# Input sections of a state-space layer as pumped steps of the scan before them

## The chip, the cores and the metric

One Trainium2 chip, all 8 of its cores; each core computes one of 8 batch rows, with the same program and no exchange between cores. The metric is the device time of the slowest core in microseconds. One execution of the kernel was also taken by the hardware profiler.

## What is computed

An adaLN layer on x of 4096 tokens by 1024 features per core: a Mamba-like mixer, then a quantized FFN, each behind a modulated layer norm.

```python
mod = (silu(c) @ wmod).reshape(8, 6, 1, -1)      # sa, ca, ga, sb, cb, gb
h = layernorm(x) * (1 + ca) + sa                  # T2
xn = layernorm(h) * ln_gamma + ln_beta
u, res = split(xn @ W_in + b_in)                  # 1024 -> 2 x 2048
u = silu(causal_conv4(u) + conv_b)
dt, B, C = split(u @ W_x)                         # 64, 16, 16
delta = softplus(dt @ W_dt + b_dt)
hs = exp(delta * A) * hs_prev + delta * u * B     # per token, 2048 x 16 states
y = sum_n(hs * C) + u * D
attn = (y * silu(res)) @ W_out + b_out + h
x = x + ga * attn
h = layernorm(x) * (1 + cb) + sb
x = x + gb * (q_linear(relu(q(q_linear(q(h), w1))), w2))   # 1024 -> 4096 -> 1024
```

## The kernel before

Everything is kept transposed: features on the 128 partitions, tokens along the row. The 4096 tokens are cut into 8 sections of 512 (`SEC`) and 4 super-sections of 1024 (`SS`). Three kinds of work run over them.

`phase_a1(s)` makes the inputs of the scan for a section. In two halves of 256 tokens it loads x (`r_x`, one buffer), does both layer norms through `layernorm_stats` (squares on VectorE, sums by matmuls with a column of ones into `PS_W[0]` and `[1]`, mean and variance on VectorE, Ln and Exp on ScalarE, two broadcasts through the ScalarE DMA queue into `r_rep`) and leaves `b_xn`. Then come 8 waves: two slices of `W_in` are loaded (`r_wsl`, two buffers), 32 matmuls fill the four banks `PS_W`, and the banks are evicted. In waves 0 to 3 (the u waves) each bank is copied by ScalarE to `r_uraw`, a halo of 3 columns is set in front (L738), VectorE does four convolution steps (L743 to L761) and ScalarE the Silu into `b_su` (L769). In waves 4 to 7 (the res waves) ScalarE does the Silu of the bank (L775) into one of three `r_small`, and POOL's queue stores it to `sres_hbm`. At the end `b_su` is stored by four POOL DMAs, and 16 matmuls with `W_x` give dt, B and C.

`phase_a2(ssec)` is the scan of a super-section. It runs over 8 blocks of two groups of 128 channels; in a block over 16 states and 2 groups, 32 iterations. An iteration has dA = exp(delta * A) on ScalarE (L907), and on VectorE `bt` = delta * u * B (L912), the scan instruction (L917), a copy of the last state (L921) and the product with C (L925); TensorE adds the product into `PS_Y` with two identity matmuls (L930). Every second state, two 512 KB broadcasts `r_Brep` and `r_Crep` are issued by ScalarE's DMA queue.

`phase_a3_ffn(s)` holds the output projection, the layer norm and the FFN of a section, with the four banks `PS_W`. It is a generator: it yields after every 16 matmuls, after every wave's eviction, after every second tile of its LN. `prep_weight` casts or quantizes a weight from HBM to HBM in pieces of 128 x 256; it yields after two pieces.

Generators wait in the list `pend`. `pump(1)` advances the first of them by one step: what it emits up to its next `yield` goes onto the engines' queues there and then. Each engine runs its queue strictly in the order in which instructions were emitted, and waits on semaphores that `Ctx.op` derives from readers and writers of each buffer. `phase_a2` pumps once per iteration, right behind the two identity matmuls, 256 times in all. `phase_a1` pumps once per m-tile, 32 times. `drain()` empties the list.

So the order is: preparation of the modulation and of `W_in`; `phase_a1(0)` to `(3)`, in which 128 pumps bring 126 of the 160 steps of the other three weights; `phase_a2(0)` with the remaining 34; `phase_a1(4)` and `(5)` by themselves; `phase_a2(1)` with `phase_a3_ffn(0)` and `(1)` pumped in; `phase_a1(6)` and `(7)`; `phase_a2(2)` with two FFN sections; `phase_a2(3)` with two; and the last two FFN sections alone. A `phase_a3_ffn` has 73 yields, so that two of them end in the 148th of the 256 pumps.

Of the kernel before, what the change touches and what calls it, by code (L numbers as in the profile page):

```python
# [185 lines left out]
def build_program(taps=False):  # L186
# [460 lines left out]
    def phase_a1(s):  # L647
        t0 = s * SEC
        for hq in range(2):
            tq = t0 + hq * QC  # L650
            xb = r_x.get()
            qi = tq // QC
            dma_sp(xb, xT4[0:128, qi * (FT * QC):(qi + 1) * (FT * QC)])
            if taps:
                dma_sp(taps_out["tap_x"].rearrange("(ft p) t -> p ft t", p=128)[:, :, tq:tq + QC],
                       xb.ap[:].rearrange("p (ft t) -> p ft t", t=QC), reads=(xb,))
            xbf = r_xbf.get()
            dve(lambda e, xb=xb, xbf=xbf: e.tensor_copy(xbf.ap[:], xb.ap[:]),  # L658
                reads=(xb,), writes=(xbf,))
            sq = r_xbf.get()  # L660
            mu1 = r_rep.get()
            rr1 = r_rep.get()
            layernorm_stats(xbf, lambda k: k * QC, FT, QC, sq, mu1, rr1)
            for ft in range(FT):
                d1 = r_small.get()
                dve(lambda e, ft=ft, d1=d1, xb=xb, mu1=mu1: e.tensor_tensor(
                    d1.ap[:, 0:QC], xb.ap[:, ft * QC:(ft + 1) * QC],
                    mu1.ap[:, 0:QC], OP.subtract), reads=(xb, mu1), writes=(d1,))
                d2 = r_small.get()
                dve(lambda e, d1=d1, d2=d2, rr1=rr1: e.tensor_tensor(  # L670
                    d2.ap[:, 0:QC], d1.ap[:, 0:QC], rr1.ap[:, 0:QC], OP.mult),
                    reads=(d1, rr1), writes=(d2,))
                act(lambda e, ft=ft, hq=hq, d2=d2: e.activation(
                    b_t2.ap[:, ft * SEC + hq * QC:ft * SEC + (hq + 1) * QC],
                    d2.ap[:, 0:QC], AF.Identity,
                    scale=c_ca1.ap[:, ft:ft + 1], bias=c_sa.ap[:, ft:ft + 1]),
                    reads=(d2, c_ca1, c_sa), writes=(b_t2,))
            sq2 = r_xbf.get()
            mu2 = r_rep.get()
            rr2 = r_rep.get()  # L680
            layernorm_stats(b_t2, lambda k: k * SEC + hq * QC, FT, QC, sq2, mu2, rr2)
            for ft in range(FT):
                e1 = r_small.get()
                dve(lambda e, ft=ft, hq=hq, e1=e1, mu2=mu2: e.tensor_tensor(
                    e1.ap[:, 0:QC],
                    b_t2.ap[:, ft * SEC + hq * QC:ft * SEC + (hq + 1) * QC],
                    mu2.ap[:, 0:QC], OP.subtract), reads=(b_t2, mu2), writes=(e1,))
                e2 = r_small.get()
                dve(lambda e, e1=e1, e2=e2, rr2=rr2: e.tensor_tensor(
                    e2.ap[:, 0:QC], e1.ap[:, 0:QC], rr2.ap[:, 0:QC], OP.mult),  # L690
                    reads=(e1, rr2), writes=(e2,))
                act(lambda e, ft=ft, hq=hq, e2=e2: e.activation(
                    b_xn.ap[:, ft * SEC + hq * QC:ft * SEC + (hq + 1) * QC],
                    e2.ap[:, 0:QC], AF.Identity,
                    scale=c_gam.ap[:, ft:ft + 1], bias=c_bet.ap[:, ft:ft + 1]),
                    reads=(e2, c_gam, c_bet), writes=(b_xn,))
        dma_gp(t2_hbm.rearrange("(ft p) t -> p ft t", p=128)[:, :, t0:t0 + SEC],
               b_t2.ap[:].rearrange("p (ft t) -> p ft t", t=SEC), reads=(b_t2,),
               writes=(trk[("t2", s)],))
# [7 lines left out]
        for wave in range(8):  # L707
# [20 lines left out]
            for mi in range(4):  # L728
                m = wave * 4 + mi
                bank = PS_W[mi]  # L730
                if m < G:
                    g = m
                    ub = r_uraw.get()
                    act(lambda e, g=g, bank=bank, ub=ub: e.activation(  # L734
                        ub.ap[:, 3:SEC + 3], bank.ap[:, 0:SEC], AF.Identity,
                        bias=c_biu.ap[:, g:g + 1]),
                        reads=(bank, c_biu), writes=(ub,))
                    _htok = dve(lambda e, g=g, ub=ub: e.tensor_copy(  # L738
                        ub.ap[:, 0:3], st_halo.ap[:, g * 3:(g + 1) * 3]),
                        reads=(st_halo,), extra=tuple(ub.ready))  # L740
                    ub.ready = list(ub.ready) + [_htok]
                    a1b = r_small.get()
                    dve(lambda e, g=g, ub=ub, a1b=a1b: e.tensor_scalar(  # L743
                        a1b.ap[:, 0:SEC], ub.ap[:, 0:SEC],
                        c_convw.ap[:, g * 4:g * 4 + 1], c_bconv.ap[:, g:g + 1],
                        op0=OP.mult, op1=OP.add), reads=(ub, c_convw, c_bconv),
                        writes=(a1b,))
                    a2b = r_small.get()
                    dve(lambda e, g=g, ub=ub, a1b=a1b, a2b=a2b: e.scalar_tensor_tensor(
                        a2b.ap[:, 0:SEC], ub.ap[:, 1:1 + SEC],  # L750
                        c_convw.ap[:, g * 4 + 1:g * 4 + 2], a1b.ap[:, 0:SEC],
                        op0=OP.mult, op1=OP.add), reads=(ub, c_convw, a1b),
                        writes=(a2b,))
                    a3b = r_small.get()
                    dve(lambda e, g=g, ub=ub, a2b=a2b, a3b=a3b: e.scalar_tensor_tensor(
                        a3b.ap[:, 0:SEC], ub.ap[:, 2:2 + SEC],
                        c_convw.ap[:, g * 4 + 2:g * 4 + 3], a2b.ap[:, 0:SEC],
                        op0=OP.mult, op1=OP.add), reads=(ub, c_convw, a2b),
                        writes=(a3b,))
                    zb = r_small.get()  # L760
                    dve(lambda e, g=g, ub=ub, a3b=a3b, zb=zb: e.scalar_tensor_tensor(  # L761
                        zb.ap[:, 0:SEC], ub.ap[:, 3:3 + SEC],
                        c_convw.ap[:, g * 4 + 3:g * 4 + 4], a3b.ap[:, 0:SEC],
                        op0=OP.mult, op1=OP.add), reads=(ub, c_convw, a3b),
                        writes=(zb,))
                    dve(lambda e, g=g, ub=ub: e.tensor_copy(
                        st_halo.ap[:, g * 3:(g + 1) * 3], ub.ap[:, SEC:SEC + 3]),
                        reads=(ub,), writes=(st_halo,))
                    act(lambda e, g=g, zb=zb: e.activation(  # L769
                        b_su.ap[:, g * SEC:(g + 1) * SEC], zb.ap[:, 0:SEC],  # L770
                        AF.Silu), reads=(zb,), writes=(b_su,))
                else:
                    rti = m - G
                    srt = r_small.get()
                    act(lambda e, rti=rti, bank=bank, srt=srt: e.activation(  # L775
                        srt.ap[:, 0:SEC], bank.ap[:, 0:SEC], AF.Silu,
                        bias=c_bir.ap[:, rti:rti + 1]),
                        reads=(bank, c_bir), writes=(srt,))
                    dma_gp(sres_hbm[rti * 128:(rti + 1) * 128, t0:t0 + SEC],
                           srt.ap[:, 0:SEC], reads=(srt,), writes=(trk[("sres", s)],))  # L780
                pump(1)

        for h in range(4):
            dma_gp(su_hbm.rearrange("(g p) t -> p g t", p=128)[:, h * 4:(h + 1) * 4,
                                                              t0:t0 + SEC],
                   b_su.ap[:, h * 4 * SEC:(h + 1) * 4 * SEC].rearrange(
                       "p (g t) -> p g t", t=SEC), reads=(b_su,),
                   writes=(trk[("su", s)],))
        if taps:
            dma_sp(taps_out["tap_su"].rearrange("(g p) t -> p g t", p=128)[:, :, t0:t0 + SEC],  # L790
                   b_su.ap[:].rearrange("p (g t) -> p g t", t=SEC), reads=(b_su,))
# [10 lines left out]
        ssec = s // 2  # L802
# [28 lines left out]
    pend = deque()  # L831
# [329 lines left out]
    pend.append(prep_weight(W_out, wout_bf, DI, DM, False, trk["wout"], True))  # L1161
    pend.append(prep_weight(w1T, w1q_bf, DM, HID, True, trk["w1q"], True))
    pend.append(prep_weight(w2T, w2q_bf, HID, DM, True, trk["w2q"], True))
    phase_a1(0)
    phase_a1(1)
    phase_a1(2)
    phase_a1(3)
    phase_a2(0)
    for ssec in range(1, NSS):
        drain()  # L1170
        if 2 * ssec + 2 < NSEC:
            phase_a1(2 * ssec + 2)
        if 2 * ssec + 3 < NSEC:
            phase_a1(2 * ssec + 3)
        pend.append(phase_a3_ffn(2 * ssec - 2))
        pend.append(phase_a3_ffn(2 * ssec - 1))
        phase_a2(ssec)
# [130 lines left out]
```

How the kernel before makes its waits and increments, by code:

```python
        def thunk(eng, sems, ws=ws, builder=builder, inc_sem=inc_sem, inc_n=inc_n):  # L86
            for s, v in ws:
                eng.wait_ge(sems[s], v)
            inst = builder(eng)
            if inc_sem is not None:
                inst.then_inc(sems[inc_sem], inc_n)
```

## Time and profile before

| | us |
|---|---|
| runs, median of 2 (lowest, highest) | 11389.5 (11387.11, 11391.89) |
| the profiled execution, its own time | 11375.23 |
| its span, slowest core (fastest core) | 11373.6 (11346.0) |
| busy in the span: VectorE, TensorE, ScalarE | 5966.0, 3271.7, 2526.2 |
| mean granted TensorE clock of the cores | 0.641 to 0.645 |

PE is TensorE's matmuls, PEld its weight loads, DVE VectorE, ACT ScalarE, POOL GpSimd, SP SyncE, and an engine with a q is its DMA queue. The granted clock is a share of 2.4 GHz, so 0.50 is 1.2 GHz. A row of the windows has from:to and the length in us, then the busy time of PE, PEld, DVE, ACT and POOL with the number of instructions in brackets, the mean granted clock, the busy share of the 16 DMA engines and the GB/s that they moved. A row of the timeline has start and duration in us, the engine, the line of the kernel, the operation, out<-in by tile names, and, in brackets, how long the engine had been idle and what released it. A row of the waits has who waited for whom, the us in total, how often, and the longest.

### The profile page before, as it was taken

The numbers are of one execution on the slowest core, as the hardware profiler recorded it, in microseconds if no ns is written. First come the engines' busy times: TensorE is split into PE (matmuls) and PEld (weight loads), VectorE is DVE, ScalarE is ACT, GpSimd is POOL, SyncE is SP. The second block draws the span as 40 slices with busy tenths as digits, with TensorE's granted clock in tenths as the row PEclk, the third lists the DMA queues.
The fourth block names the chain that finished last, engine by engine and source line by source line (L and its number), as shares of the span: only waits on it lengthen the run. The fifth ranks groups of instructions, "written<-read, shape, count | busy, mean of one in ns | idle before, by whom it ended". The sixth has DMA issues, their size and how long they took to land.

```text
span 11373.6 us, 62713 instructions; the slowest of 8 cores (11346.0 to 11373.6 us)
## 1 busy us (share of the span) xinstructions
PE 3271.7 (29%) x10552; PEld 1121.4 (10%) x10752; DVE 5966.0 (52%) x8224; ACT 2526.2 (22%) x3452; POOL 209.7 (2%) x372
## 2 busy tenths in 40 slices
PE   0101211111012223434343234342422243432265
PEld 0000000000000001111110011110100011100022
DVE  1102132221578886266668843566688666688401
ACT  0011111121222222223232222232322231322112
POOL 0000000000000000000000000000000000000000
PEclk9997655555555555667675566676755666655587
DMA  1112212122221111222222122232321223221232
GB/s 51 56 60 54 75 51 66 57 60 64 66 67 54 64 62 51 79 84 94 90 85 75 63 60 83 74 102 79 93 69 59 78 87 92 83 82 63 64 99 71
DMA packets 416729, 814.80 MB, mean 72 GB/s; under 512 B 50896, under 2 KB 240080, under 8 KB 414288
## 3 DMA queue, kind: packets, MB, share of 16 engines
q1 hardware_dynamic: 304336, 460.24, 13.4%
q10 hardware_dynamic: 87552, 274.77, 8.3%
q0 software_dynamic: 24448, 75.78, 1.8%
q14 instruction: 296, 2.42, 0.1%
q8 instruction: 97, 1.59, 0.1%
HBM read 699.17 MB, written 105.12 MB: 71 GB/s over the span
## 4 chain that ended last, share of the span: by engine, by line
DVE 33%; DMA 23%; PE 19%; issue 14%; ACT 9%; SPq 2%; DVEq 1%; ACTq 0%; POOLq 0%; POOL 0%
DVE r_h L917 16%; PE ps L1084 5%; DVE r_bt L912 5%; PE ps L717 4%; PE ps L1126 3%; DMA r_wst<-wmod 3%; PE ps L995 3%; DMA r_Brep<-bc_hbm 3%; DMA r_wst<-W_in 2%; DMA r_rep<-r_statb 2%; DMA r_wsl<-yg_hbm 2%; DVE r_tmp L925 2%; DMA r_wst<-w1T 2%; DMA r_wst<-w2T 2%; ACT r_f L1101 1%
## 5 line engine op out<-in xcount | busy, mean ns | idle before, releaser
L917 DVE TENSOR_TENSOR_SCAN r_h<-r_dA,st_h,r_bt 128x1024 f32<-128x1024 bf16 x1024 | 2406.5, 2350 | 154.2 <-ACT r_dA L907 50.4
L930 PE MATMUL ps<-r_tmp,c_eye 128*128 128x512 bf16 x2005 | 926.5, 558 | 4500.1 <-DVE r_tmp L925 4275.7
L907 ACT ACTIVATE r_dA<-b_dl,c_A 128x1024 bf16<-128x1024 bf16 x1024 | 1164.4, 1144 | 2384.0 <-DVE r_h L917 2317.3
L925 DVE TENSOR_TENSOR r_tmp<-r_h,r_Crep 128x1024 bf16<-128x1024 f32 x1024 | 1254.1, 1225 | 42.3 <-issue 9.7
L717 PE MATMUL ps<-b_xn,r_wsl 128*128 128x512 bf16 x2000 | 606.0, 464 | 1531.2 <-DMA r_wsl<-win_bf 1128.5
L912 DVE TENSOR_TENSOR r_bt<-b_du,r_Brep 128x1024 bf16<-128x1024 bf16 x1024 | 700.2, 684 | 209.6 <-DMA r_Brep<-bc_hbm 209.6
L930 PEld LDWEIGHTS ps<-r_tmp,c_eye 128*128 128x128 bf16 x2048 | 155.9, 102 | 5190.7 <-issue 5143.5
L1084 PE MATMUL ps<-b_xq,r_wsl 128*128 128x512 bf16 x2007 | 604.6, 462 | 131.5 <-ACT r_f L1101 78.1
L1126 PE MATMUL ps<-b_h2q,r_wsl 128*128 128x512 bf16 x2011 | 507.1, 406 | 54.5 <-DMA r_wsl<-w2q_bf 24.2
L563 DVE TENSOR_SCALAR r_wst<-r_wst 128x256 f32<-128x256 f32 x256 | 75.0, 293 | 846.7 <-ACT r_wst L559 846.7
L995 PE MATMUL ps<-r_wsl 128*128 128x512 bf16 x1003 | 338.8, 507 | 301.8 <-DMA r_wsl<-yg_hbm 297.0
L717 PEld LDWEIGHTS ps<-b_xn,r_wsl 128*128 128x128 bf16 x2048 | 232.0, 114 | 1905.0 <-issue 1767.7
L1106 DVE TENSOR_SCALAR r_f<-r_f 128x512 f32<-128x512 f32 x256 | 109.3, 427 | 551.9 <-ACT r_f L1101 551.9
L658 DVE CAST r_xbf<-r_x 128x2048 bf16<-128x2048 f32 x16 | 19.6, 1224 | 695.9 <-DMA r_x<-xT 695.7
L1101 ACT ACTIVATE r_f<-ps,c_b1m 128x512 f32<-128x512 f32 x256 | 172.5, 674 | 652.7 <-PE ps L1084 652.7
L559 ACT ACTIVATE r_wst<-r_wst,c_cst 128x256 f32<-128x256 f32 x256 | 129.2, 505 | 768.4 <-DMA r_wst<-w2T 420.9
L487 DVE CAST r_wsl<-r_wst 128x128 bf16<-128x128 f32 x384 | 87.1, 227 | 383.5 <-DMA r_wst<-wmod 345.0
L1084 PEld LDWEIGHTS ps<-b_xq,r_wsl 128*128 128x128 bf16 x2048 | 236.7, 116 | 502.6 <-issue 370.5
L738 DVE COPY r_uraw<-st_halo 128x3 bf16<-128x3 bf16 x128 | 21.7, 170 | 499.7 <-ACT r_uraw L734 499.7
L599 PE MATMUL ps<-r_xbf,c_ones 128*1 128x256 bf16 x256 | 58.0, 404 | 757.7 <-DVE r_xbf L658 550.1
L1018 DVE TENSOR_TENSOR r_f<-r_f,r_small 128x512 f32<-128x512 f32 x64 | 44.0, 687 | 422.6 <-ACT r_f L1011 421.4
L1126 PEld LDWEIGHTS ps<-b_h2q,r_wsl 128*128 128x128 bf16 x2048 | 209.6, 104 | 345.9 <-issue 147.6
(110 smaller groups left out, 3310.8 us busy)
## 6 DMA issues: line engine op xcount, KB each, us to landing
r_Brep<-bc_hbm ACTq DMA_DIRECT2D x256, 512.0 KB, 3.8
r_Crep<-bc_hbm ACTq DMA_DIRECT2D x256, 512.0 KB, 4.9
r_wsl<-win_bf SPq DMA_DIRECT2D x128, 512.0 KB, 3.9
r_wsl<-w1q_bf SPq DMA_DIRECT2D x128, 512.0 KB, 3.8
r_wsl<-w2q_bf SPq DMA_DIRECT2D x128, 512.0 KB, 3.9
r_wsl<-wout_bf SPq DMA_DIRECT2D x64, 512.0 KB, 3.6
r_wsl<-yg_hbm SPq DMA_DIRECT2D x64, 512.0 KB, 4.4
r_wst<-wmod SPq DMA_DIRECT2D x384, 64.0 KB, 1.8
```

Source lines behind the costliest of these rows:

```text
L559: act(lambda e, w=w, t1=t1, cw=cw: e.activation(t1.ap[:, 0:cw], w.ap[:, 0:cw], AF.Identity, scale=64.0, bias=c_cst.ap[:, 6:7]), reads=(w, ...
L717: tok = pe(lambda e, k=k, ko=ko, mi=mi, bank=bank, wb=wb: e.matmul(bank.ap[:, 0:SEC], wb.ap[:, ko + mi * 128:ko + (mi + 1) * 128], b_xn.ap ...
L907: act(lambda e, gi=gi, idx=idx, dA=dA: e.activation(dA.ap[:], b_dl.ap[:, gi * SS:(gi + 1) * SS], AF.Exp, scale=c_A.ap[:, idx:idx + 1]), re ...
L912: dve(lambda e, gi=gi, bt=bt, Brep=Brep, no=no: e.tensor_tensor(bt.ap[:], b_du.ap[:, gi * SS:(gi + 1) * SS], Brep.ap[:, no:no + SS], OP.mu ...
L917: dve(lambda e, dA=dA, bt=bt, hb=hb, idx=idx: e.tensor_tensor_scan(hb.ap[:], dA.ap[:], bt.ap[:], st_h.ap[:, idx:idx + 1], op0=OP.mult, op1 ...
L925: dve(lambda e, hb=hb, tmp=tmp, Crep=Crep, no=no: e.tensor_tensor(tmp.ap[:], hb.ap[:], Crep.ap[:, no:no + SS], OP.mult), reads=(hb, Crep), ...
L930: pe(lambda e, bank=bank, tmp=tmp, hh=hh, n=n: e.matmul(bank.ap[:, 0:512], c_eye.ap[:], tmp.ap[:, hh * 512:(hh + 1) * 512], start=(n == 0) ...
L995: yg=ygc: e.matmul(bank.ap[:, 0:SEC], w.ap[:, ko + mi * 128:ko + (mi + 1) * 128], yg.ap[:, ko:ko + SEC], start=(k == 0), stop=(k == G - 1)),
L1084: hc=hc: e.matmul(bank.ap[:, 0:HC], wb.ap[:, ko + mi * 128:ko + (mi + 1) * 128], b_xq.ap[:, k * SEC + hc * HC:k * SEC + (hc + 1) * HC], st ...
L1101: act(lambda e, m=m, hc=hc, bank=bank, tb=tb: e.activation(tb.ap[:, 0:HC], bank.ap[:, 0:HC], AF.Identity, scale=1.0 / 64.0, bias=c_b1m.ap[ ...
L1106: dve(lambda e, tb=tb, tb2=tb2: e.tensor_scalar(tb2.ap[:, 0:HC], tb.ap[:, 0:HC], MAGIC, 127.0, op0=OP.subtract, op1=OP.min), reads=(tb,), ...
L1126: w2s=w2cur: e.matmul(bank.ap[:, 0:HC], w2s.ap[:, ko + mi * 128:ko + (mi + 1) * 128], b_h2q.ap[:, k * HC:(k + 1) * HC], start=(k == 0), st ...
```

## The change

`phase_a1` becomes a generator. It yields after each of its two LN halves, after each of its 8 waves, and after the stores of `b_su`: 11 yields, so 12 pumps with the last part, against 32 pumps that it made itself and that now are gone. `phase_a1(0)` and `(1)` are run to their ends at once. `phase_a1(2)` and `(3)` are appended to `pend` behind the three weight preparations and so run as steps in `phase_a2(0)`; `(4)` and `(5)` go ahead of the two FFN sections in `phase_a2(1)`, `(6)` and `(7)` in `phase_a2(2)`. The pumps suffice: 163 for the weights and 24 for two sections in the first scan stage, 24 and 148 in the second and third, out of 256 each. No instruction of the computation is added or removed; the order on each queue changes.

```diff
--- before.py
+++ after.py
@@ -694,6 +694,7 @@
                     e2.ap[:, 0:QC], AF.Identity,
                     scale=c_gam.ap[:, ft:ft + 1], bias=c_bet.ap[:, ft:ft + 1]),
                     reads=(e2, c_gam, c_bet), writes=(b_xn,))
+            yield
         dma_gp(t2_hbm.rearrange("(ft p) t -> p ft t", p=128)[:, :, t0:t0 + SEC],
                b_t2.ap[:].rearrange("p (ft t) -> p ft t", t=SEC), reads=(b_t2,),
                writes=(trk[("t2", s)],))
@@ -778,7 +779,7 @@
                         reads=(bank, c_bir), writes=(srt,))
                     dma_gp(sres_hbm[rti * 128:(rti + 1) * 128, t0:t0 + SEC],
                            srt.ap[:, 0:SEC], reads=(srt,), writes=(trk[("sres", s)],))
-                pump(1)
+            yield
 
         for h in range(4):
             dma_gp(su_hbm.rearrange("(g p) t -> p g t", p=128)[:, h * 4:(h + 1) * 4,
@@ -786,6 +787,7 @@
                    b_su.ap[:, h * 4 * SEC:(h + 1) * 4 * SEC].rearrange(
                        "p (g t) -> p g t", t=SEC), reads=(b_su,),
                    writes=(trk[("su", s)],))
+        yield
         if taps:
             dma_sp(taps_out["tap_su"].rearrange("(g p) t -> p g t", p=128)[:, :, t0:t0 + SEC],
                    b_su.ap[:].rearrange("p (g t) -> p g t", t=SEC), reads=(b_su,))
@@ -1161,17 +1163,19 @@
     pend.append(prep_weight(W_out, wout_bf, DI, DM, False, trk["wout"], True))
     pend.append(prep_weight(w1T, w1q_bf, DM, HID, True, trk["w1q"], True))
     pend.append(prep_weight(w2T, w2q_bf, HID, DM, True, trk["w2q"], True))
-    phase_a1(0)
-    phase_a1(1)
-    phase_a1(2)
-    phase_a1(3)
+    for _ in phase_a1(0):
+        pass
+    for _ in phase_a1(1):
+        pass
+    pend.append(phase_a1(2))
+    pend.append(phase_a1(3))
     phase_a2(0)
     for ssec in range(1, NSS):
         drain()
         if 2 * ssec + 2 < NSEC:
-            phase_a1(2 * ssec + 2)
+            pend.append(phase_a1(2 * ssec + 2))
         if 2 * ssec + 3 < NSEC:
-            phase_a1(2 * ssec + 3)
+            pend.append(phase_a1(2 * ssec + 3))
         pend.append(phase_a3_ffn(2 * ssec - 2))
         pend.append(phase_a3_ffn(2 * ssec - 1))
         phase_a2(ssec)
```

## Rows read from the trace of the kernel before

**Rows 1.** Windows of the stages (columns as explained above).
```profile
965.40:2853.50 1888.10, 363.21 (x1324) 151.12 (x1348) 443.76 (x1240) 345.79 (x635) 52.61 (x88) 0.58 0.22 61
2853.50:4355.50 1502.00, 279.16 (x555) 42.80 (x566) 1181.78 (x1213) 371.86 (x406) 15.11 (x28) 0.50 0.18 61
4355.50:4845.60 490.10, 194.56 (x670) 75.05 (x682) 173.18 (x440) 122.67 (x200) 26.09 (x44) 0.66 0.26 70
4367.70:4845.60 477.90, 191.84 (x664) 74.32 (x676) 170.42 (x436) 120.50 (x196) 25.02 (x42) 0.66 0.26 69
4845.60:6596.10 1750.50, 598.31 (x1872) 197.16 (x1910) 1255.95 (x1373) 455.29 (x538) 26.27 (x48) 0.62 0.25 80
8838.80:8860.60 21.80, 4.75 (x10) 1.13 (x10) 7.53 (x13) 9.17 (x14) 2.15 (x4) 0.50 0.49 157
10614.30:11373.60 759.30, 380.23 (x1323) 146.15 (x1350) 116.38 (x300) 125.13 (x204) 10.76 (x20) 0.74 0.28 82
```

**Rows 2.** Timeline of a plain scan iteration: start, length, engine, line, idle before.
```profile
3298.83 2.35 DVE L917 TENSOR_TENSOR_SCAN r_h<-r_dA,st_h,r_bt 128x1024 f32<-128x1024 bf16 x1
...
3301.28 1.15 ACT L907 ACTIVATE r_dA<-b_dl,c_A 128x1024 bf16<-128x1024 bf16 x1 [3.41 <-DVE r_h L917]
...
3301.46 1.23 DVE L925 TENSOR_TENSOR r_tmp<-r_h,r_Crep 128x1024 bf16<-128x1024 f32 x1
...
3302.83 1.01 PE L930 MATMUL ps<-r_tmp,c_eye 128*128 128x512 bf16 x2 [3.55 <-DVE r_tmp L925]
...
3303.39 2.35 DVE L917 TENSOR_TENSOR_SCAN r_h<-r_dA,st_h,r_bt 128x1024 f32<-128x1024 bf16 x1
```

**Rows 3.** Windows of two blocks of the first scan stage, with and without weight steps.
```profile
2853.50:3176.60 323.10, 30.97 (x61) 4.38 (x62) 170.56 (x249) 63.94 (x92) 0.00 (x0) 0.50 0.20 61
4211.10:4355.50 144.40, 30.96 (x61) 4.38 (x62) 136.49 (x125) 34.43 (x30) 0.00 (x0) 0.50 0.15 51
```

**Rows 4.** Waits, W_in preparation: total us, times, longest.
```profile
ACT r_wbf L570 <- DMA r_wst<-W_in: 367.3, 128, 3.2
```

**Rows 5.** Windows of section 4 alone: LN halves, u waves, res waves, W_x.
```profile
4367.70:4442.30 74.60, 14.34 (x64) 7.05 (x64) 36.04 (x118) 22.51 (x40) 2.20 (x3) 0.55 0.30 53
4442.30:4540.00 97.70, 41.13 (x129) 14.91 (x133) 43.95 (x91) 20.43 (x32) 0.00 (x0) 0.66 0.15 43
4540.00:4594.20 54.20, 37.04 (x122) 13.81 (x123) 5.67 (x14) 8.97 (x15) 6.54 (x12) 0.80 0.34 107
4594.20:4599.80 5.60, 3.61 (x16) 1.49 (x16) 0.00 (x0) 3.54 (x6) 1.08 (x2) 1.00 0.13 47
```

**Rows 6.** Timeline: a step of FFN's LN inside the last scan stage.
```profile
9009.37 0.29 DVE L1045 TENSOR_TENSOR r_small<-r_xbf,r_rep 128x256 bf16<-128x256 bf16 x1 [3.72 <-DMA r_rep<-r_statb]
```

**Rows 7.** Timeline: first and second u wave of section 4.
```profile
4442.72 8.37 PE L717 MATMUL ps<-b_xn,r_wsl 128*128 128x512 bf16 x31 [14.73 <-ACT b_xn L692]
...
4451.46 0.69 ACT L734 ACTIVATE r_uraw<-ps,c_biu 128x512 bf16<-128x512 f32 x1 [9.48 <-PE ps L717]
...
4481.69 0.67 ACT L734 ACTIVATE r_uraw<-ps,c_biu 128x512 bf16<-128x512 f32 x1
...
4486.41 0.67 ACT L734 ACTIVATE r_uraw<-ps,c_biu 128x512 bf16<-128x512 f32 x1
...
4490.59 0.63 ACT L769 ACTIVATE b_su<-r_small 128x512 bf16<-128x512 bf16 x1 [3.51 <-DVE st_halo L766]
```

**Rows 8.** Timeline, ScalarE: the switch of tables before the first scan stage.
```profile
2840.07 1.28 ACT L872 ACT_TABLE_LOAD   x1
...
2841.36 0.63 ACT L872 ACTIVATE r_f<-r_f 128x512 f32<-128x512 f32 x1
```

**Rows 9.** Timeline: the four Silu of a res wave of section 4.
```profile
4562.83 1.84 ACT L775 ACTIVATE r_small<-ps,c_bir 128x512 bf16<-128x512 f32 x3 [8.90 <-PE ps L717]
...
4567.68 0.69 ACT L775 ACTIVATE r_small<-ps,c_bir 128x512 bf16<-128x512 f32 x1 [3.01 <-DMA sres_hbm<-r_small]
```

**Rows 10.** Timeline: bt behind a step of FFN, waiting for its broadcast.
```profile
9035.22 0.69 DVE L912 TENSOR_TENSOR r_bt<-b_du,r_Brep 128x1024 bf16<-128x1024 bf16 x1 [2.73 <-DMA r_Brep<-bc_hbm]
```

## Prediction

> **What bounds the kernel now.** I read the page first, then the windows by stage, then single iterations. The page shows an even mixture in which VectorE works most and is still idle for nearly half of the span, so a mean over the span says little: the question is how well the stages lie over one another, and that is read from the windows [rows 1]. There are four scan stages. The first takes 1502.0 us with VectorE busy 1181.8 of it; the second takes 1750.5 us with two FFN sections pumped in, and two more are like it. Between them stand stages without any scan: 1888.1 us from the first cast of `phase_a1(0)` to the first scan, 490.1 us for `phase_a1(4)` and `(5)` (a second such gap holds `(6)` and `(7)`), and 759.3 us of FFN at the end. In a 490.1 us gap VectorE works 173.2 us. This is what invites the change: 6 of the 8 input sections are to go into the scans.
>
> The scan itself is one in-order chain on VectorE [rows 2]: scan, state copy, product with C (`r_tmp`), next `bt`, next scan, 4.56 us from start to start without a gap. ScalarE makes dA as soon as a scan has freed its buffer, so it is one iteration ahead. VectorE has nothing spare. A pumped step can be hidden only so far as VectorE waits for none of it before the next iteration, and ScalarE isn't held up for longer than its lead.
>
> **What the change takes away.** (a) Before the first scan: only `a1(0)` and `a1(1)` remain, and without the 126 weight steps pumped between their m-tiles. Two input sections without such steps, with the lead-in to the scan behind them, take 477.9 us [rows 1]. 1888.1 - 477.9 = 1410 us go. (b) Both gaps with `a1(4)` to `(7)` close to what lies between two scan stages that follow directly, 21.8 us [rows 1]: 2 x (490.1 - 21.8) = 937 us. Together 2347 us.
>
> **What it puts into the scans: weight steps.** 126 steps of two pieces come into the first scan stage, so that all 160 are there; now there are 34, all quantized. The block of 32 iterations full of steps takes 323.1 us, the one without 144.4 [rows 3]: 178.7 / 31 = 5.77 us per quantized step (31, since the last falls behind the last scan of the block). Afterwards there are 128 of these: 94 more x 5.77 = 542 us, and 10 us for three more block ends that fall on such a step (an estimate). The 32 `W_out` steps have no VectorE work; in a scan no row shows them. Bounds: 0 (hidden) and 5.77 as a quantized one. Their chain is serial on SP: a load stands behind the store of the piece before, and ScalarE waits 367.3 / 128 = 2.87 us for each such load in the `W_in` preparation [rows 4], plus its own copy of about 0.45 (an estimate: it has 256 columns where a Silu with 512 takes 0.69 [rows 9]): 3.3 per piece, 6.65 per step. Against the 4.56 of an iteration this is 2.1 us over, x 32 = 67 us, which I take; ends 0 and 185. Weight steps: 542 + 10 + 67 = 619 us.
>
> **What it puts in: input sections.** Alone, a section is 74.6 us for the two LN halves, 97.7 for the four u waves, 54.2 for the four res waves, 5.6 for the W_x product [rows 5]. In a scan each yield leaves one piece that no later instruction may pass on its engine. Let T be the end of the product in iteration i. Without a step the next scan starts at T + 0.70 [rows 2].
>
> LN half: 37.3 us alone, a ping-pong of VectorE, TensorE, ScalarE and two broadcasts. All VectorE instructions in it stand before the next `bt`. That such a chain isn't shortened inside a scan stage is seen in the FFN's own LN, where VectorE still stands 3.72 us before the first subtraction, for the broadcast [rows 6]. Then dA (1.15), which is not made ahead: 37.3 + 0.2 + 1.15 - 0.7 = 38.0 us. Two: 76.
>
> u wave: TensorE first runs the pair of the iteration (1.1 us after T), then 32 matmuls; alone, the first eviction starts 9.15 us after the start of the burst (31 matmuls from 4442.72, one more of 0.4 before them whose record is missing, eviction at 4451.46) [rows 7]. VectorE's next instruction is the halo copy, which waits for that eviction: T + 10.25. Each m-tile then takes 4.72 us (eviction to eviction [rows 7]), the first 1.4 more because of the table load. Fourth eviction: 10.25 + 1.4 + 14.16 = 25.8. Its Silu starts 4.18 later and takes 0.63: 30.6. Now ScalarE must load the Exp table back, 1.28 [rows 8], and make dA, 1.15: scan at T + 33.1. Cost 32.4, x 4 = 129.6 us. Alone it is 24.4: what is lost is the start of the next wave's matmuls under the last convolution, the table load back, and dA.
>
> res wave: 10.25, table load 1.3, fourth Silu 4.85 behind the first (there are only three `r_small`; it waits for a store on POOL) [rows 9], 0.69, table load back 1.28, dA 1.15: scan at T + 19.6; cost 18.9, x 4 = 75.6 us. Alone 13.6.
>
> W_x: 1.1 + 7.2 (3.61 busy at clock 1.00 [rows 5], in a scan at half of it) + 1.8 for three copies + 1.15 - 0.7 = 10.6. The step that holds only POOL stores is free: nobody waits for POOL in it; its price without this cover would be that of four issues, 3 us.
>
> Broadcasts: every fourth iteration `r_Brep` is issued by ScalarE's queue behind the step's work: behind a step of FFN VectorE stands 2.73 us for it [rows 10]. Here the table load (1.28) runs beside the same wait, but dA's start also moves; I take 1.9, between 0 and 2.73, at 3 of 12 steps: 6 us.
>
> Sum 76 + 129.6 + 75.6 + 10.6 + 6 = 298 us, that is 66 more than the 232 alone. SP's loads of W_in slices and x wait for no step (slices are freed by the wave before, x by the first half's subtractions), so I put them at nothing; if uncovered each would show its landing of 4 to 6 us. Six sections: 1788 us.
>
> **Where a page bears on it.** At a switch the trace shows 1.28 us from one activation to the next and nothing else: the load starts at 2840.07, the Exp at 2841.36 [rows 8]. The Trainium skill, page "ScalarE: Activation LUTs", section "What ACT_TABLE_LOAD costs", puts a drain of 1.38 us on top, 2.66 in all. By that rule 96 switches would give 132 us more; by the row, none. The same row says more: the load stands before L872 (Exp) though Silu ran last, so no set in use holds both. The skill's "ScalarE activation tables: per-element evaluation and per-set limits", section "Table sets in the compiler and the runtime", has loads placed by greedy longest run; a set with both would have carried on over the Exp. The trace agrees with that.
>
> **Sum.** -2347 + 619 + 1788 = +60 us. The profiled execution took 11375.2 us (span 11373.6): 11435. The median of the runs is 14 us above it: 11389.5 + 60 = 11450 us. Serial stages of 2.3 ms vanish and reappear inside the scans.
>
> **Rivals.** (1) *Matmul bursts stay at the lower clock, slower.* The 16 of W_x take 3.61 us at clock 1.00 [rows 5], so 32 at 0.50 take 14.4 instead of 9.15: 5.3 x 48 waves = 252 us, 11,702, +2.7%. For it: plain scan blocks show a granted clock of 0.50 [rows 3], and u waves come 37 us apart. Against: a burst after 14.7 us of idle still got its 31 matmuls done in 8.37 us [rows 7], and the scan stage with FFN shows 0.62 on the mean [rows 1]. It decides from (228 - 60) / 48 = 3.5 us per wave on. (2) *Steps hide as FFN does, faster.* Two FFN sections add 1750.5 - (1502.0 - 34 x 5.77) = 445 us to a scan, 222 each, against 380 alone [rows 1]: 0.585. At that ratio a section costs 136, and the time is 11450 - 6 x 162 = 10,478. Against: FFN yields after 16 matmuls and evicts a step later; `a1` yields only after the eviction, so its VectorE work sits directly behind 32 matmuls. (3) *Sections cost as alone, 232:* 11450 - 6 x 66 = 11,054, -2.9%. It needs dA to be ready and tables not to switch. (4) *A drain at each switch,* 132 us as worked out above: 11,582; the trace's row speaks against it.
>
> **How the numbers follow.** Forecast 0.78, (1) 0.09, (2) 0.04, (3) 0.06, (4) 0.03. Bounds inside the forecast: `W_out` steps -67 to +118 and 10 us per section either way, +-60 (an estimate), so 11,323 to 11,628. The range 11,300 to 11,640 takes in (4) as well and leaves 0.19 out. About 2% is what a measurement of this kernel can tell from no change: faster by more 0.10 (2 and 3), slower by more 0.09, within 0.81.
>
> **What would show it.** First scan at about 1443 us in the profile. First scan stage 1502 + 619 + 596 = about 2717 us, second and third 1750 + 596 = 2347, fourth as before. Scan-to-scan distance with a quantized step still 9.5 to 10, with a `W_out` step 6.7, with an LN half 42 to 43, with a u wave 37, with a res wave 23. 18 table loads become about 100, VectorE's idle time before L738 and L917 is where the time stands. Wrong would be: u waves under 30 (overlap I don't see), bursts of 13 us (rival 1), loads of `r_wsl` or `r_x` that end the waits.

## The result, and the profile after

| | kernel before | changed kernel |
|---|---|---|
| median of the runs, us | 11388.68 (8 runs) | 11429.14 (9 runs) |
| lowest, highest | 11377.62, 11403.69 | 11418.23, 11460.39 |
| ratio | 1 | 1.0038, 95% interval 1.0027 to 1.0049 |
| span of the profiled execution | 11373.6 | 11421.3 |

The changed kernel is 0.4% slower, 31 to 56 us: a small loss, clear of noise, within the 2% that were called no change. The forecast was 11,450 us (+60).

First the stages, by the same windows as in [rows 1]: from:to and length, busy time of PE, PEld, DVE, ACT, POOL, granted clock, DMA share and GB/s. They are the serial stage, the first scan stage, the short lead-in between, the second, third and fourth scan stage, and the FFN at the end.

```profile
969.40:1462.60 493.20, 191.82 (x676) 73.96 (x676) 170.61 (x436) 121.09 (x197) 26.32 (x44) 0.66 0.25 68
1462.60:4178.10 2715.50, 460.34 (x1238) 119.31 (x1238) 1451.87 (x2017) 631.85 (x872) 41.35 (x72) 0.53 0.21 64
4178.10:4200.40 22.30, 4.06 (x10) 1.11 (x10) 7.47 (x11) 8.13 (x13) 2.15 (x4) 0.58 0.45 151
4200.40:6526.10 2325.70, 778.37 (x2582) 273.19 (x2582) 1421.61 (x1801) 604.61 (x753) 49.97 (x88) 0.63 0.24 74
6548.00:8876.90 2328.90, 780.60 (x2582) 273.57 (x2582) 1421.34 (x1801) 604.62 (x753) 49.96 (x88) 0.63 0.25 73
8900.00:10661.30 1761.30, 606.10 (x1910) 197.76 (x1910) 1256.39 (x1373) 455.28 (x538) 23.70 (x44) 0.62 0.25 79
10661.30:11421.30 760.00, 382.22 (x1350) 146.34 (x1350) 116.39 (x300) 125.13 (x204) 10.78 (x20) 0.74 0.28 82
```

The serial 1888.1 us of [rows 1] have become 493.2, and both gaps of 490.1 are lead-ins of 22. The first scan stage has grown from 1502.0 to 2715.5, the second from 1750.5 to 2325.7 and the third as much. VectorE's busy time in the second stage rose by 166 us, the stage by 575: what was put in brought its waits along.

Then what VectorE waits for (total us, how often, the longest):

```profile
DVE r_bt L914 <- DMA r_Brep<-bc_hbm: 509.8, 118, 24.4
DVE r_h L919 <- ACT r_dA L909: 500.1, 107, 19.7
DVE r_uraw L739 <- ACT r_uraw L735: 483.4, 128, 11.9
...
DVE r_wst L563 <- ACT r_wst L559: 461.0, 128, 5.5
```

The same waits of the kernel before were these:

```profile
DVE r_wst L563 <- ACT r_wst L559: 846.7, 222, 16.4
...
DVE r_uraw L738 <- ACT r_uraw L734: 499.7, 94, 20.3
...
DVE r_bt L912 <- DMA r_Brep<-bc_hbm: 209.6, 72, 6.5
...
DVE r_h L917 <- ACT r_dA L907: 50.4, 36, 1.7
```

So 386 us of waiting for ScalarE in the weight steps went, and the halo copy waits as long as ever (500 and 483 us) though it now stands inside a scan. What is new is that the scan instruction waits for dA: 500 us, where it was 50. And the broadcasts are waited for 300 us longer.

Last, a u wave inside the second scan stage, from the product in front of it on, and the start of the next wave (start, length, engine, line, operation, tiles, idle before and releaser):

```profile
4361.44 1.23 DVE L927 TENSOR_TENSOR r_tmp<-r_h,r_Crep 128x1024 bf16<-128x1024 f32 x1
...
4372.39 0.69 ACT L735 ACTIVATE r_uraw<-ps,c_biu 128x512 bf16<-128x512 f32 x1 [14.41 <-PE ps L718]
4373.18 0.17 DVE L739 COPY r_uraw<-st_halo 128x3 bf16<-128x3 bf16 x1 [10.52 <-ACT r_uraw L735]
...
4376.57 1.28 ACT L770 ACT_TABLE_LOAD   x1 [3.49 <-DVE st_halo L767]
...
4387.83 0.67 ACT L735 ACTIVATE r_uraw<-ps,c_biu 128x512 bf16<-128x512 f32 x1
...
4392.01 0.63 ACT L770 ACTIVATE b_su<-r_small 128x512 bf16<-128x512 bf16 x1 [3.51 <-DVE st_halo L767]
4392.66 1.28 ACT L909 ACT_TABLE_LOAD   x1
4393.95 1.15 ACT L909 ACTIVATE r_dA<-b_dl,c_A 128x1024 bf16<-128x1024 bf16 x1
4395.27 2.35 DVE L919 TENSOR_TENSOR_SCAN r_h<-r_dA,st_h,r_bt 128x1024 f32<-128x1024 bf16 x1 [2.74 <-ACT r_dA L909]
...
4397.90 1.23 DVE L927 TENSOR_TENSOR r_tmp<-r_h,r_Crep 128x1024 bf16<-128x1024 f32 x1
4399.27 1.01 PE L932 MATMUL ps<-r_tmp,c_eye 128*128 128x512 bf16 x2 [26.98 <-DVE r_tmp L927]
4400.08 9.21 PE L718 MATMUL ps<-b_xn,r_wsl 128*128 128x512 bf16 x32
4409.39 0.69 ACT L735 ACTIVATE r_uraw<-ps,c_biu 128x512 bf16<-128x512 f32 x1 [14.29 <-PE ps L718]
```

VectorE stands 10.52 us for the first eviction, which starts 9.72 us behind the end of the product (4362.67). In the next wave the product ends at 4399.13, and the eviction starts 10.26 us later, behind 32 matmuls of 9.21 us together. The fourth eviction is 15.44 us behind the first, the Silu 4.18 behind that, then the table is loaded back for 1.28 without a gap on either side, and dA is made: the scan starts 32.6 us behind the end of the product before the wave.

### The profile page after: what moved, and what is told of

It reads as the page before. It is cut to its first block, busy times and chain, and to the rows that moved or that the text cites. A ratio compares the mean times of both kernels' runs of the same rounds, so it can differ in the third digit from the quotient of the medians.

```text
span 11421.3 us, 62829 instructions; the slowest of 8 cores (11378.0 to 11421.3 us)
## 1 busy us (share of the span) xinstructions
PE 3275.1 (29%) x10752; PEld 1127.4 (10%) x10752; DVE 5962.6 (52%) x8224; ACT 2631.4 (23%) x3536; POOL 208.7 (2%) x372
## 4 chain that ended last, share of the span: by engine, by line
DVE 32%; DMA 23%; PE 20%; issue 12%; ACT 10%; SPq 1%; DVEq 1%; ACTq 1%; POOL 0%; POOLq 0%
DVE r_h L919 16%; PE ps L1086 5%; PE ps L718 5%; DVE r_bt L914 4%; DMA r_Brep<-bc_hbm 4%; PE ps L1128 3%; DMA r_wst<-wmod 3%; PE ps L997 3%; DVE r_tmp L927 3%; DMA r_wst<-W_in 2%; DMA r_rep<-r_statb 2%; DMA r_wsl<-yg_hbm 2%; PE ps L932 2%; DMA r_wst<-W_out 1%; ACT r_f L1103 1%
## 5 line engine op out<-in xcount | busy, mean ns | idle before, releaser
L718 PE MATMUL ps<-b_xn,r_wsl 128*128 128x512 bf16 x2048 | 580.2, 449 | 168.7 <-ACT r_uraw L735 112.6
L563 DVE TENSOR_SCALAR r_wst<-r_wst 128x256 f32<-128x256 f32 x256 | 74.2, 290 | 461.0 <-ACT r_wst L559 461.0
```

Source lines behind the costliest of these rows:

```text
L718: tok = pe(lambda e, k=k, ko=ko, mi=mi, bank=bank, wb=wb: e.matmul(bank.ap[:, 0:SEC], wb.ap[:, ko + mi * 128:ko + (mi + 1) * 128], b_xn.ap ...
```

## Experiments

All ratios are to the kernel before, run on the same chip beside each kernel; its median was 11,389 to 11,467 us. Microseconds that are said of a ratio are that share of 11,390 us. The changed kernel has 1.0038. Where distances from scan to scan are given, they are read from the starts of the scan instructions in the trace.

**The two parts by themselves.** One kernel moves only the weight steps:

```diff
@@ kernel before, phase_a1
-                pump(1)
```

> One part of the change alone: phase_a1(0) to (3) stay serial and phase_a1(4) to (7) stay in their gaps, but the weight steps are no longer pumped between the m-tiles and all run in the first scan stage. Theory A (the change is the sum of two parts of opposite sign; a weight step costs 5.8 us in a scan and 6 to 8 in a section): first scan at about 1920 us instead of 2853, first scan stage 1502 + 619 = 2121 us; total 11389 - 946 + 619 = 11,062 us, ratio 0.971. Theory B (both parts are neutral, since the steps cost the same wherever they stand): ratio 1.00, 11,390 us.

Measured: 0.9728, interval 0.9713 to 0.9743 (11143 us against 11451). The serial stage and the first scan stage of it:

```profile
1007.00:1953.80 946.80, 382.41 (x1348) 147.62 (x1348) 336.42 (x863) 234.99 (x383) 50.77 (x84) 0.66 0.26 68
1953.80:4115.90 2162.10, 283.65 (x566) 42.81 (x566) 1287.14 (x1589) 483.16 (x658) 17.70 (x32) 0.50 0.22 66
```

The serial stage was expected at 942 us (946 less than 1888.1), the scan stage at 2121. The other kernel moves only `phase_a1(4)` to `(7)`:

```diff
@@ changed kernel, shortened
+                if own:                  # in phase_a1(s, own=False), per m-tile
+                    pump(1)
...
+    for s0 in range(4):
+        for _ in phase_a1(s0, True):
+            pass
-    for _ in phase_a1(0):                # and (1); (2) and (3) appended to pend
...
```

> The other part alone for the gaps: phase_a1(0) to (3) with their weight steps as in the kernel before, phase_a1(4) to (7) as steps in the second and third scan stage. Theory A (a section costs 66 us more in a scan than alone; the stages of the changed kernel showed 2326 and 2329 us): 2 x (2327 - 1750.5) - 2 x 468.3 = +216 us, 11,605 us, ratio 1.019. Theory B: ratio 1.00. A third theory, that sections hide in a scan and weight steps are what loses: ratio 0.98 or below.

Measured: 1.0177, interval 1.0156 to 1.0199. Its second scan stage, with two input and two FFN sections:

```profile
4427.80:6770.60 2342.80, 784.03 (x2582) 274.50 (x2582) 1422.10 (x1801) 604.65 (x753) 50.18 (x88) 0.63 0.25 73
```

This settles where the gain went. The weight steps alone bring 2.7%, 310 us. The four sections of the gaps alone cost 1.8%, 202 us, 50 each. All together give +43 us, so the two other sections cost about 43 + 310 - 202 = 151 us, 75 each (their lead-in grew too, below), if the parts add. The windows make it less: 493.2 + 2715.5 us in the changed kernel against 946.8 + 2162.1 with the weight steps alone are 100 us, 50 each; the two traces needn't be of one chip. Either way the change is a sum of a gain and of a loss of nearly the same size, and its half with the weight steps would have been a good kernel.

**The table switches.**

```diff
@@ changed kernel, L770 and L776
-                        AF.Silu), reads=(zb,), writes=(b_su,))
+                        AF.Identity), reads=(zb,), writes=(b_su,))
```

> The changed kernel with Identity instead of Silu in phase_a1, so the activation is left out of u and res and no table is switched in the scans. Theory A (a switch costs its 1.28 us and nothing more; two switches a wave on the path): 48 waves x 2 x 1.28 = 123 us less than the changed kernel, about 11,306 us, ratio to the kernel before 0.993. The rule of a drain on top (2.66 us a switch): 255 us less, 11,174, ratio 0.981. If switches lie off the path: no less than 11,400.

Measured: 0.9930, interval 0.9914 to 0.9946. Against 1.0038 that is 1.08% or 123 us, as much as 96 loads of 1.28 us; the intervals allow 92 to 154, so 255 us for a switch of 2.66 are excluded. That it came out so exactly is in part luck. From scan to scan the 48 waves in the scan stages are shorter by only 84 us in all than in the changed kernel's trace: 36 of them by 2.2 us on the mean, where two loads are 2.56, but the 12 that stand in front of a broadcast by 0.5. There the load back runs while VectorE waits for the broadcast anyway:

```profile
4355.53 1.28 ACT L909 ACT_TABLE_LOAD   x1 [0.54 <-issue]
4356.83 1.15 ACT L909 ACTIVATE r_dA<-b_dl,c_A 128x1024 bf16<-128x1024 bf16 x1
4358.09 0.69 DVE L914 TENSOR_TENSOR r_bt<-b_du,r_Brep 128x1024 bf16<-128x1024 bf16 x1 [3.79 <-DMA r_Brep<-bc_hbm]
```

The Trainium skill, page "ScalarE: Activation LUTs", section "What ACT_TABLE_LOAD costs", puts a drain of 1.38 us on top of the load; here, behind a Silu that ends just before, trace and run show the load alone (4392.66 and 4393.95 above).

**The matmuls of a wave away from their evictions.** First with a yield after each 16 matmuls, then with one more before the evictions:

```diff
@@ changed kernel, phase_a1, waves
                            inc=(mi == 3))
+                yield
+            yield          # only in the second kernel
             for mi in range(4):
                 PS_W[mi].ready = [tok]
```

> The changed kernel with a yield after each 16 matmuls of a wave, so that the evictions and their VectorE work are emitted one iteration after the second half of the matmuls. Theory A (what a wave costs in a scan is mostly VectorE and ScalarE standing behind the 32 matmuls of the same step, 10 us a wave): u wave 32 to about 27, res wave 19 to about 10, 346 us less than the changed kernel: 11,083 us, ratio to the kernel before 0.973; VectorE's wait before the halo copy falls below 5 us a wave. Theory B (the added time is the work itself, tables and conv): as the changed kernel, ratio 1.004.

> As the kernel with split waves, with one more yield between the second half of the matmuls and the evictions, so that a whole iteration lies between. If in the split kernel VectorE and ScalarE still stand behind the matmuls of the step before (theory A, bursts of 16 at the lower clock take 6.8 us against an iteration of 4.56): u wave's distance 28 to 26 us, res wave 14 to 7, 24 x 2 + 24 x 7 = 216 us less than the split kernel, ratio to the kernel before 0.949. If what is left of a wave is its own ping-pong of ScalarE and VectorE: as the split kernel, 0.9675.

Measured: 0.9675 (0.9654 to 0.9696) and 0.9460 (0.9443 to 0.9478): 413 and 658 us less than the changed kernel. In the second, the waits are these:

```profile
DVE r_bt L916 <- DMA r_Brep<-bc_hbm: 347.6, 103, 11.9
DVE r_h L921 <- ACT r_dA L911: 296.4, 115, 9.3
...
DVE r_uraw L741 <- ACT r_uraw L737: 223.2, 104, 11.8
```

and the head of a u wave in a scan stage reads so:

```profile
4118.39 3.62 PE L718 MATMUL ps<-b_xn,r_wsl 128*128 128x512 bf16 x16
...
4122.11 0.69 ACT L737 ACTIVATE r_uraw<-ps,c_biu 128x512 bf16<-128x512 f32 x1 [5.28 <-PE ps L718]
...
4125.15 1.23 DVE L929 TENSOR_TENSOR r_tmp<-r_h,r_Crep 128x1024 bf16<-128x1024 f32 x1
4126.29 0.17 DVE L741 COPY r_uraw<-st_halo 128x3 bf16<-128x3 bf16 x1
```

The eviction runs while VectorE scans, and the halo copy starts at the end of the product without a wait. From scan to scan, the step with a u wave's evictions takes 37 us in the changed kernel (medians), 28 with the first cut and 26 with both; that of a res wave 22, 14 and 9. No operation was removed: the step was only cut where it waits. The reason given for the second cut was not met, though: in both kernels the first burst of 16 of a wave took 4.1 to 6.2 us, not 6.8, and the second 3.62; the granted clock around the one shown (4117.70 to 4122.20) is 1.00. These distances also explain only about 170 of the second cut's 245 us; the rest wasn't looked into.

**The layer norms cut into steps,** with whole waves, and then with both cuts together:

```diff
@@ layernorm_stats as a generator for phase_a1
+        yield            # behind the 16 sums
         mu = r_stat.get()
...
+        bcast(mu_rep, ...)
+        yield            # behind Ln and Exp
         rb = r_statb.get()
...
         bcast(r_rep_, ...)
+        yield            # and one more between the two norms
```

> The changed kernel with the layer norms of phase_a1 cut into steps: a yield behind the sums, behind the Ln and Exp, behind the second broadcast, and between the two norms. The waves stay whole. Theory A (an LN half costs 38 us in a scan, of which VectorE works 18; the rest is waiting for TensorE, ScalarE and the broadcasts): about 18 us less at each of 12 halves, 216 us less than the changed kernel, ratio to the kernel before 0.985. Theory B (it is bound by the work of VectorE and ScalarE together): 1.004.

> Both: waves with the idle iteration and layer norms in steps. If the waits are independent of each other the savings add: ratio 0.949 - 0.019 = 0.930, 10,590 us against 11,390. If one hides the other or the 256 pumps run short (100 steps and 163 in the first scan stage, seven are left over and run alone): 0.94 and above.

Measured: 1.0001 (0.9990 to 1.0012) and 0.9493 (0.9475 to 0.9510). Both missed. The first is 42 us less than the changed kernel where 216 were expected, the second is no better than the waves alone (0.9460). In the first, the eight iterations with the first LN half of section 4 take 75.7 us, 39 more than eight plain ones: as much as the uncut half.

```profile
4193.40:4269.10 75.70, 14.17 (x48) 4.69 (x48) 51.93 (x91) 20.22 (x28) 0.00 (x0) 0.55 0.22 60
```

Two things in its timeline say why:

```profile
4206.88 0.41 ACT L702 ACTIVATE r_stat<-r_stat 1x256 f32<-1x256 f32 x1
...
4207.43 1.15 ACT L975 ACTIVATE r_dA<-b_dl,c_A 128x1024 bf16<-128x1024 bf16 x1
4208.74 2.35 DVE L985 TENSOR_TENSOR_SCAN r_h<-r_dA,st_h,r_bt 128x1024 f32<-128x1024 bf16 x1 [1.87 <-ACT r_dA L975]
...
4224.69 0.33 SPq L137 DMA_DIRECT2D r_x<-xT  x1
...
4225.12 0.85 SPq L137 DMA_DIRECT2D r_wsl<-win_bf  x2
...
4225.23 0.47 ACTq L137 DMA_DIRECT2D r_Brep<-bc_hbm  x1
...
4233.44 0.69 DVE L980 TENSOR_TENSOR r_bt<-b_du,r_Brep 128x1024 bf16<-128x1024 bf16 x1 [8.44 <-DMA r_Brep<-bc_hbm]
```

A short step in which ScalarE follows VectorE costs a wait of 1.9 us here, because the next dA stands behind it; cutting multiplies such steps. And the broadcasts come every four iterations, so with eight steps two of each half stand in front of one. Where the half itself starts with a broadcast, as here, these are its two longest. The broadcast is issued among the loads of x and of two slices of `W_in` and needs 8.2 us to its reader (the median from issue to landing is 3.8 us in the page of before). The DMA engines are nearly full then, as the window of these 8.2 us says (busy share 0.89, 318 GB/s):

```profile
4225.20:4233.40 8.20, 0.00 (x0) 0.00 (x0) 0.00 (x0) 2.74 (x3) 0.00 (x0) 0.50 0.89 318
```

How much this is shows when the 12 halves are compared. Uncut, each takes 37.4 to 41.1 us more than plain iterations. Of the nine cut ones without a block end (the longer iteration that closes a block of 32), two take 30: in section 2 the step in front of each broadcast is the one with the sums, in which ScalarE has nothing to do. The other seven take 35.5 to 39.4. In the kernel with both cuts the 263 steps also don't fit into the 256 pumps: seven run alone, and the lead-in to the second stage takes 63 us, about 40 more than the others.

**The u wave's own ping-pong,** on top of both cuts:

```diff
@@ phase_a1, u waves: the next bank is evicted ahead of this one's Silu
+                    if mi == 0:
+                        evict_u(m, 0, ubs)
+                    if mi < 3:
+                        evict_u(m + 1, mi + 1, ubs)
```

> The kernel with both splits, and in the u waves the eviction of the next m-tile emitted ahead of the Silu of this one, in all 8 sections. Theory: an m-tile takes 4.72 us since VectorE stands 1.4 us behind Silu and eviction; without that 3.3. 32 u waves x 3 x 1.4 = 134 us less than with both splits, ratio 0.918. If VectorE is held by something else (buffers r_small), no change against 0.930.

Measured: 0.9352 (0.9336 to 0.9367), 161 us less than without it where 134 were expected; the ratio of 0.918 was missed because the one before it was. The first three scan stages are 99 us shorter by their windows, and 24 u waves with 3 x 1.4 us are 101: so the 1.4 us between a Silu and VectorE's next m-tile stood on the path there. In the 8 waves ahead of the scans that is inferred, not read.

**The broadcasts issued two iterations early,** on four kernels:

```diff
@@ phase_a2, shortened
-                if n % 2 == 0:
-                    Brep = r_Brep.get(); ...   # and r_Crep, right before dA
+                if n % 2 == 0:
+                    Brep, Crep = ahead
...
+                    if n % 2 == 1 and gi == 0:
+                        ahead = load_bc(par, (n + 1) % NS)
```

> The changed kernel with r_Brep and r_Crep issued two iterations before their first use (at the odd state before, in the buffers that the pair before last has left), instead of right before it. Theory: a step that holds ScalarE lets the broadcast pair start only behind it, and VectorE then stands for its landing: 2.8 us at 32 quantized weight steps, 4.6 at 8 W_out steps, 1.9 at 18 steps of sections, 2.7 at about 48 steps of FFN, 2 at 32 block starts: 355 us. Ratio to the kernel before 1.004 - 0.031 = 0.973. If the wait only shows what dA would wait for anyway: 0.995 to 1.004.

> The same edit on the kernel before, which has fewer steps in its scans: 8 weight steps, none of sections: 22 + 130 + 64 = 216 us, ratio 0.981. With it on both sides the change of this study would read 0.973 / 0.981 = 0.992, so 1.2% of its gain went to this wait. If both move alike, the wait isn't where the gain of the change went.

> The kernel with split layer norms and the same edit. In the split kernel an LN half has 8 steps, so its two long steps stand in front of a broadcast pair in every half, together with SP's loads of x and W_in. Theory (the split failed because of this collision): with the broadcasts ahead a half costs 27 us instead of 38, 130 us less than the changed kernel with the broadcasts ahead: ratio 0.973 - 0.0115 = 0.962. Rival (the split's steps cost as much as they hide, 1 to 3 us each for a dA that is late): 0.973.

> The fastest kernel so far (split waves and layer norms, evictions one m-tile ahead) with the broadcasts ahead. Its VectorE waits 512 us for r_Brep at 132 places. If most of that is landing, 370 us go: ratio 0.935 - 0.032 = 0.903, 10,280 us. If the 512 us are waits that dA takes over: 0.93.

Measured: the changed kernel 0.9862 (0.9848 to 0.9877), the kernel before 0.9844 (0.9828 to 0.9861), the one with cut layer norms 0.9802 (0.9787 to 0.9817), the fastest 0.9162 (0.9146 to 0.9177). All four gained less than expected of them: 200 us of 355, 178 of 216, 68 of 130 (against the changed kernel with the same edit), 216 of 370. By the windows the changed kernel gained 12 us in its first scan stage and 38 to 53 in each of the others, so it is the weight steps, put at 126 of the 355, that gained next to nothing. In the changed kernel 11.3 us of waiting for a broadcast are left, and the line that remains is

```profile
DVE r_h L928 <- ACT r_dA L918: 787.4, 192, 20.3
```

The 1009.9 us for broadcasts and dA together have become 787.4, and VectorE's wait in the quantized weight steps grew from 461.0 to 521.4. So of the 510 us that stood against the broadcasts, some 350 came back in front of other instructions: they had been the step in front. The time itself fell by 200 us, which is about what the landing was worth. The longest of these waits in the changed kernel shows the same in one place: of its 24.4 us, 20 had passed before the broadcast was issued.

```profile
3435.36 0.46 ACTq L137 DMA_DIRECT2D r_Brep<-bc_hbm  x1
...
3439.97 0.69 DVE L914 TENSOR_TENSOR r_bt<-b_du,r_Brep 128x1024 bf16<-128x1024 bf16 x1 [24.41 <-DMA r_Brep<-bc_hbm]
```

The edit is worth 200 us on the changed kernel and 178 on the kernel before: my idea that 1.2% of the gain had gone there falls, it is 0.2% (and the intervals allow none). For the layer norms the collision was part of the cause: with the broadcasts ahead, the nine cut halves without a block end take 29 to 32 us in place of 30 to 39, and uncut ones 37 to 39 still. In time the cut is worth 0.6%, 68 us, with the broadcasts ahead and 42 without; the intervals of these two overlap, so the distances carry this and not the ratios. What remains, the late dA of each step, fits the timeline but wasn't varied by itself.

## Why the prediction was right, point by point

The forecast of +60 us is the difference of two sums, 2347 us that go and 2407 that come, and +40 were measured (+48 from one profiled span to the other, of which 8 lie in the fourth scan stage). By the windows 2332 went (1394.9 at the start, 937.2 in the gaps) and the three scan stages grew by 2366. Each sum was met within 2%; that the net came so close is also luck, since the misses of both have the same sign and partly cancel.

**What goes away.** The serial stage came out 15 us longer than 477.9, and the first scan started at 1462.6 us, not 1443. The cause is in the lead-in:

```profile
1447.11 0.75 POOL L137 DMA_DIRECT2D su_hbm<-b_su  x1 [3.12 <-DMA su_hbm<-b_su]
...
1454.06 0.69 DVE L881 TENSOR_TENSOR b_du<-r_sug,b_dl 128x1024 bf16<-128x1024 bf16 x1 [21.42 <-DMA r_sug<-su_hbm]
```

The first scan reads what `phase_a1(1)` has only just stored, and VectorE waits 21.4 us for the last POOL store and the load behind it. The window I took as its model, that of sections 4 and 5 before the second stage, has no such dependence: the second stage reads sections 2 and 3. The mechanism was in the code, and I had overlooked it. The same wait, 21.9 us, stands in the 63 us lead-in of the kernel with both cuts, where section 3 ends just before the scan that reads it.

**Weight steps.** Forecast 619 us, with 2.1 us over a plain iteration for a `W_out` step and 5.77 for the others. The kernel with these steps alone shows 2162.1 - 1502.0 = 660; in the changed kernel some 629 are left for them when the sections are taken off by their distances. The term that was too small is that of `W_out`: three of four iterations take 6.2 to 6.9 us, as the 6.7 written down, but every fourth, the one with the broadcasts, takes 11 to 12. The first 31 cost 94 us over plain ones (106 in the kernel with weight steps alone), where 2.1 each are 65. I had put a price on the broadcasts for sections and left it out here. It isn't one of their place alone: issued two iterations ahead they still leave 103 us, spread over two of four steps, and a piece of `W_out` beside them is waited for 4 to 5 us where it is 2 to 3 otherwise. That the first scan stage hit 2715.5 for 2717 is thus two misses that cancel, since a section cost a little less.

**Input sections.** Forecast 298 us each in a scan. The second stage grew by 575.2, 288 each; by the distances from scan to scan it is 290 to 293 in all six. An LN half takes 42 to 46, a u wave 36 to 39.5, the step with only stores 4.6, as written down; a res wave 21 to 25, but 26 and 29 in front of two broadcasts; the W_x step 13 to 18, where 15 was forecast. The sum over T in the u wave, eviction at T + 10.25 and scan at T + 33.1, is met by the second wave of the timeline (10.26, and the scan at 4432.28 is T + 33.15); the first comes at T + 9.72 and T + 32.6. The price of the broadcasts (36 us for six sections) was a small term. The two kernels with broadcasts ahead gained 22 us apart, and the intervals allow from none to more than 50, so they don't test it.

**The switches.** 1.28 us each and no drain, as [rows 8] read; 102 loads in place of 18. But in front of a broadcast a load is mostly hidden, which the forecast had only as a choice of 1.9 us for the broadcast.

**The rivals.** Bursts at the lower clock: 32 matmuls take 8.0 to 9.6 us in all 48 waves, against 14.4; excluded. Sections hidden as FFN's are: not here. With both cuts of the waves a section costs (2121.2 - 1750.5) / 2 = 185 us in the second stage, where this rival had 136 and the uncut one costs 288: the yields account for two thirds of that distance. I had named that reason and not its worth. Sections at their price alone: the kernel with only sections 4 to 7 moved would have had to be 1.00, it is 1.018. A drain at each switch: excluded above.

## What to carry over

Moving work into another chain's shadow hides it only from the point where it stops waiting for itself: put the cut between an operation and the first instruction, on any engine of the host chain, that waits for its result, and leave one host iteration between. Price a moved part by what it costs in its new place, in the order of each queue, and each part of a change by itself: here some 310 us of gain and 350 of loss, by the ratios, lay behind a ratio of 1.004. Finer cuts aren't free where each small step still delays the engine that runs ahead.

## What I had not expected of the hardware

A 512 KB broadcast with a median of 3.8 us to landing took 8.2 us to its reader when a load of x and two `W_in` slices were issued within a microsecond around it. The DMA engines are busy 0.2 to 0.3 of the time in the long stages, yet 0.89 in those 8.2 us: a mean over a stage hides such a moment. And a wait that the trace puts down to a transfer was for more than half the time of the instructions ahead of it in the issuing queue: 510 us by the profile, about 200 when the transfer was taken off the path.
